# Token logits with the weight columns stationary and the pixels streaming, in a GroupNorm, dynamic-filter and quantised-convolution kernel

## What was changed

The 20 weight columns, padded with zeros to 32, become the stationary operand, and the 196 pixels of an image stream. The four images of a chunk write to four groups of 32 partitions of one PSUM tile. ScalarE copies that tile (128 x 196) to SBUF, and two TensorE transposes of 98 pixels each give the logits with pixels on the partitions. VectorE then reads 20 of each 32 columns.

```diff
-        wd_t = sb("wd_t", [P, NL])
+        wd_t = sb("wd_t", [P, PART])
+        lg_rows = sb("lg_rows", [P, PX])
...
-        logits = front_ps[0:HPX, 0:2 * HB * NL]
+        lg_ps = front_ps[:, 0:PX]
+        lg_turned = front_ps[0:HPX, 2 * P:4 * P]
...
                 for i in range(HB):
                     pe.wait_ge(g_ready, HB * c + i + 1)
-                    for h in range(2):
-                        o = (HB * h + 2 * (i % 2) + i // 2) * NL
-                        tokens = cols(g_sb, c, i, PX)[:, h * HPX:(h + 1) * HPX]
-                        mm = pe.matmul(logits[:, o:o + NL], tokens, wd_t[:], start=True, stop=True)
+                    o = PART * (2 * (i % 2) + i // 2)
+                    mm = pe.matmul(lg_ps[o:o + PART, :], wd_t[:], cols(g_sb, c, i, PX), start=True, stop=True)
+                mm.then_inc(lg_ready, 1)
+
+            def turn_logits(c):
+
+                if not exists(c):
+                    return
+                pe.wait_ge(lg_taken, c + 1)
+                for h in range(2):
+                    mm = pe.transpose(lg_turned[:, h * P:(h + 1) * P], lg_rows[:, h * HPX:(h + 1) * HPX], ident[:])
                 mm.then_inc(logits_ready, 1)
...
             moments(0, 2)
+            turn_logits(0)
             moments(0, 3)
             token_logits(1)
...
             pe.matmul(fits_ps, q_fits[:], q_fits[:], start=True, stop=True).then_inc(fits_ps_ready, 1)
+            turn_logits(1)
             keep_warm(6)
...
-                convolve(c - 3, 26, 34)
+                convolve(c - 3, 26, 28)
+                turn_logits(c + 2)
+                convolve(c - 3, 28, 34)
                 turn_probabilities(c + 1)
...
+            def take_logits(c):
+
+                if not exists(c):
+                    return
+                act.wait_ge(lg_ready, c + 1)
+                if c >= 1:
+                    act.wait_ge(logits_ready, c)
+                act.copy(lg_rows[:], lg_ps).then_inc(lg_taken, 1)
+
...
             normalise(0)
             mean_and_bias(0)
+            take_logits(0)
             scale_weights(2)
             normalise(1)
             exponentials(0)
             scale_weights(0)
+            take_logits(1)
             scale_weights(1)
             high_parts(0)
             take_rows(0)
...
                 if c % 2:
                     own_tap(c)
                 take_conv(c - 3, 0)
+                take_logits(c + 2)
                 take_rows(c + 1)
...
-            lv = logits.rearrange("p (r k) -> p r k", k=TAPS)
+            lv = lg_turned.rearrange("p (b n) -> p b n", n=PART)[:, :, 0:NL].rearrange("p b (h k) -> p b h k", k=TAPS)
```

More of the change, by code:

```diff
@@ L163, in build @@
         g_ready, logits_ready = sem("g_ready"), sem("logits_ready")
+        lg_ready, lg_taken = sem("lg_ready"), sem("lg_taken")
         mx_ready, dif_ready, ex_ready = sem("mx_ready"), sem("dif_ready"), sem("ex_ready")
@@ L367, in _ @@
             pe.wait_ge(wdt_ready, 1)
+            pe.wait_ge(zeroed, 1)
             for t in range(KK):
@@ L473, in high_parts @@
                 if c == 0:
-                    act.wait_ge(zeroed, 2)
+                    act.wait_ge(zeroed, 3)
                 act.copy(parts[c % 2][:, :, :, 0, 0:NL].bitcast(F32R),
@@ L713, in taps_maximum @@
                 dve.wait_ge(logits_ready, c + 1)
-                dve.tensor_reduce(mx[c % 2][:], lv, AX.X, ALU.max).then_inc(mx_ready, 1)
+                dve.tensor_reduce(mx[c % 2][:].rearrange("p (b h) -> p b h", h=HEADS), lv, AX.X, ALU.max).then_inc(mx_ready, 1)
             def shifted_logits(c):
@@ L720, in shifted_logits @@
                 dve.wait_ge(mx_ready, c + 1)
-                dve.tensor_tensor(dif[c % 2][:], lv, mx[c % 2][:].unsqueeze(2).to_broadcast([HPX, ROWS, TAPS]),
+                dve.tensor_tensor(dif[c % 2][:].rearrange("p (b h) k -> p b h k", h=HEADS), lv,
+                                  mx[c % 2][:].rearrange("p (b h) -> p b h", h=HEADS).unsqueeze(3).to_broadcast(
+                                      [HPX, 2 * HB, HEADS, TAPS]),
                                   ALU.subtract).then_inc(dif_ready, 1)
@@ L850, in fixed_zeros, with part_zeros @@
             def fixed_zeros():
+                dve.memset(wd_t[:, NL:PART], 0.0).then_inc(zeroed, 1)
+            def part_zeros():
                 for t in parts:
@@ L862, in _ @@
             mean_squares(0, 0)
+            fixed_zeros()
             dve.wait_ge(wdt_ps_ready, 1)
-            dve.tensor_copy(wd_t[:], turn_ps[:, 0:NL]).then_inc(wdt_ready, 1)
+            dve.tensor_copy(wd_t[:, 0:NL], turn_ps[:, 0:NL]).then_inc(wdt_ready, 1)
             negative_mean(0, 0)
@@ L882, in _ @@
             mean_squares(0, 3)
-            fixed_zeros()
+            part_zeros()
             taps_maximum(0)
```

## The program it belongs to

```python
def _L0_conv_ref(x, W_weight):          # T = 8 frames, H = 4 heads, K = 5 taps
    xt = x.reshape(n, T, c, h, w).transpose(1, 0, 3, 4, 2).reshape(T, B, c)
    w_logits = jnp.einsum('tbc,oc->tbo', xt, W_weight).reshape(T, B, H, K)
    weights = jax.nn.softmax(w_logits, axis=-1)
    xpad = jnp.pad(xt, ((PAD_L, 0), (0, 0), (0, 0)))
    windows = jnp.stack([xpad[k:k + T] for k in range(K)], axis=-1)
    win = windows.reshape(T, B, H, R, K)
    out = jnp.einsum('tbhrk,tbhk->tbhr', win, weights).reshape(T, B, c)
...
x = x + _L0_conv_ref(_gn(x), L0_conv_W_weight)
x = x + _L1_conv_ref(_gn(x), L1_conv_weight, L1_conv_bias, L1_conv_delta, L1_conv_coded)
```

## Where the time went without the edit

| what | value |
|---|---|
| device time, median of 3 | 142.57 us (142.21 to 143.38) |
| span of the profiled execution | 139.7 us |
| TensorE matmul busy | 112.5 us, 81% |
| VectorE busy | 105.1 us, 75% |
| GpSimd busy | 72.0 us, 52% |
| ScalarE busy | 58.0 us, 42% |
| TensorE clock granted, mean | 0.872 of full |
| chain that ended last | VectorE 41%, TensorE 38%, ScalarE 5% |
| VectorE busy from 60 to 80 us | 18.58 of 20.00 us |
| TensorE busy from 60 to 80 us | 18.77 of 20.00 us |

### Profiler output for the unedited kernel

One profiled execution on the slowest core, in us unless ns is written; L12 is line 12 of the kernel. 1 busy time (PEld: TensorE's weight loads), 2 busy tenths in 40 slices (PEclk: granted clock), 3 DMA queues, 4 the chain that ended last, 5 costly groups with the idle time before them and its releaser, 6 DMA issues.

```text
span 139.7 us, 1985 instructions
## 1 busy us (share of the span) xinstructions
PE 112.5 (81%) x628; PEld 105.6 (76%) x628; DVE 105.1 (75%) x280; ACT 58.0 (42%) x145; POOL 72.0 (52%) x90
## 2 busy tenths in 40 slices
PE   0358999678984866899969989997929997999990
PEld 0348998477883745899869979996919986999980
DVE  0439834795899969999997999999895799823221
ACT  0306846413407364525645763652553260455000
POOL 6035133053468089339928996691996770545000
PEclk9999999965595555599995999999986999999997
DMA  4858830000000000001001003101001110103311
GB/s 128 253 157 219 224 110 0 2 0 0 5 0 0 0 2 0 2 5 57 0 9 56 0 0 115 62 0 57 5 0 57 57 57 7 57 0 114 121 57 57
DMA packets 9178, 7.18 MB, mean 51 GB/s; under 512 B 826, under 2 KB 9038, under 8 KB 9166
## 3 DMA queue, kind: packets, MB, share of 16 engines
q1 hardware_dynamic: 8720, 7.01, 16.7%
q10 hardware_dynamic: 446, 0.01, 0.2%
HBM read 3.81 MB, written 3.21 MB: 50 GB/s over the span
## 4 chain that ended last, share of the span: by engine, by line
DVE 41%; PE 38%; ACT 5%; issue 5%; DMA 4%; POOL 2%; ACTq 1%; DVEq 0%
PE conv_ps L321 17%; DVE prod L778 10%; PE front_ps L277 6%; PE tap_ps L311 5%; DVE st L665 5%; DVE pr L741 4%; DVE parts L758 4%; DMA bias_sb<-in_L_conv_bias_dram 4%; ACT own L509 3%; DVE q L810 3%; DVE x_sb L778 3%; PE turn_ps L263 2%; PE turn_ps L292 2%; DVE std L750 2%; PE conv_ps L328 2%
## 5 line engine op out<-in xcount | busy, mean ns | idle before, releaser
L321 PE MATMUL conv_ps<-q,w_hi 128*128 128x364 f32 (+1 forms) x144 | 50.9, 353 | 0.2 <-DVE q L810 0.2
L321 PE MATMUL conv_ps<-q,w_lo 128*128 128x364 f32 (+1 forms) x144 | 49.6, 345 | 0.0
L616 POOL TENSOR_TENSOR x_sb<-x_sb,prod 128x784 f32<-128x784 f32 (+3 forms) x26 | 39.9, 1541 | 9.2 <-DVE x_sb L778 4.7
L597 POOL TENSOR_TENSOR rstd<-ve,neg_half 128x4 f32<-128x4 f32 x16 | 17.6, 1099 | 34.7 <-DVE ve L705 34.7
L321 PEld LDWEIGHTS conv_ps<-q,w_hi 128*128 128x128 f32 x144 | 28.8, 200 | 0.6 <-DVE q L810 0.6
L321 PEld LDWEIGHTS conv_ps<-q,w_lo 128*128 128x128 f32 x144 | 29.0, 201 | 0.0
L311 PE MATMUL tap_ps<-rows,sel 128*128 128x392 f32 (+1 forms) x64 | 22.1, 425 | 5.4 <-DVE x_sb L778 3.6
L494 ACT ACTIVATE u<-x_sb,sh,scl 128x196 f32<-128x196 f32 x32 | 15.7, 554 | 19.4 <-POOL sh L605 19.4
L665 DVE BATCH_NORM_STATS2 st<-x_sb 128x6 f32<-128x196 f32 x64 | 18.4, 347 | 3.1 <-DMA x_sb<-in_x_dram 1.7
L311 PEld LDWEIGHTS tap_ps<-rows,sel 128*128 128x128 f32 x64 | 13.2, 234 | 8.1 <-DVE x_sb L778 4.3
L435 ACT ACTIVATE g_sb<-x_sb,sh,rstd 128x196 f32<-128x196 f32 x32 | 15.0, 542 | 7.5 <-POOL sh L605 7.5
(11 more groups left out here) (76 smaller groups left out, 131.3 us busy)
## 6 DMA issues: line engine op xcount, KB each, us to landing
x_sb<-in_x_dram SPq DMA_DIRECT2D x8, 392.0 KB, 3.8
out_dram<-x_sb SPq DMA_DIRECT2D x16, 196.0 KB, 2.5
wc_raw<-in_L_conv_weight_dram SPq DMA_DIRECT2D x1, 576.0 KB, 4.7
wd_raw<-in_L_conv_W_weight_dram ACTq DMA_DIRECT2D x1, 10.0 KB
delta_sb<-in_L_conv_delta_dram ACTq DMA_DIRECT2D x1, 0.5 KB
coded_sb<-in_L_conv_coded_dram ACTq DMA_DIRECT2D x1, 0.5 KB
bias_sb<-in_L_conv_bias_dram ACTq DMA_DIRECT2D x1, 0.5 KB
```

Source lines behind the costliest of these rows:

```text
L321: return pe.matmul(o, weights[:, dy * KS + dx, :], q[:, pair, r0 + dy - 1:r1 + dy - 1, c0 + 2 * (dx - 1):c1 + 2 * (dx - 1)], **flags)
L597: pool.tensor_tensor(s[:], ve[g][i][:], neg_half[:], ALU.pow).then_inc(rstd_ready[g], 1)
L616: pool.tensor_tensor(xs, xs, prod[c % 2][j][:, f * PX:CW], ALU.add).then_inc(added, 1)
```

## Expected

VectorE was taken as nearly always busy mid-kernel, with logits on the chain only in the prologue and first iteration. 142.6 + 0.9 (prologue) - 1.0 (first iteration) + 1.2 (odd iterations) gave about 143.7 us, range 141.2 to 147.0.

## On the chip

Change in run time: +1.3%.

The changed kernel took 144.43 us (median; 143.75 to 144.75) where the kernel before took 142.39: a ratio of 1.0133, interval 1.0089 to 1.0177. Measured again beside a later set of runs it took 143.48 us (141.77 to 145.08, twelve executions) against 142.47. The two pairs of medians lie 2.0 and 1.0 us apart, the two intervals reach from nothing to 2.5 us, and one kernel's executions scatter by as much. The change made the kernel no faster; how much slower it made it is known no better than that.

A forecast was written before the change was run, and what follows sets the result against it.

The forecast's parts named there:

- the four column groups run side by side: New logits matmuls on TensorE: four of 196 columns overlap, roughly 0.8 us at low clock, 0.4 at high; three to one.
- the prologue loses 0.9 us: Prologue: matmul, ScalarE copy, then transposes put off the first softmax and the turned probabilities by about 0.9 us.
- The first iteration gives back 1.0: First iteration, where the logits bound: the change gives back about 1.0 us.
- only the odd iterations lose, 0.4 us each, since a 1.05 us wait absorbs the rest: Odd iterations: copy behind own_tap stalls TensorE; the wait before the moments absorbs most; 0.4 us remains, 1.2 over three.

## Looking back

### Why the prediction was near, and which steps missed

The forecast was 143.7 us within 141.2 to 147.0, and slower as the likelier side; the changed kernel took 144.43, and 143.48 when measured again.

Two causes of about the same size ate what the shorter logits gave: a wait, and a longer stretch at the low clock. The prediction had the wait, which it put on the slow side, and not the clock.

The wait: the change inserts a hop between two runs of work on TensorE, the copy by ScalarE, and TensorE, which works in order, stands in front of the transposes until that copy is done: 9.2 us over six waits in the loop. Such a wait alone, put into the kernel before with a copy that nothing reads, made it 143.78 us, a ratio of 1.0132 (1.0061 to 1.0204). The clock: with a few matmuls that compute nothing ("filler") behind the logits of iterations 0 to 2, to keep TensorE busy, the changed kernel stood at 1.0019; with that filler and the copy moved forward in ScalarE's program, so that TensorE did not wait for it, at 0.9812; with the copy moved forward and no filler, at 0.9993. So removing the wait is worth 2.1%, and the filler 1.8%.

Below, a stretch runs from the start of one chunk's logits to the start of the next chunk's.

The step "the four column groups run side by side" held. Two matmuls of 128 columns took 1.03 us at the low clock, so four of 196 one after another would be about 3.2; the changed kernel took 0.88 us for a chunk at that clock and 0.54 at the high one, where the eight records last 329 ns or more each and all start within about 0.2 us. The Trainium skill, "TensorE: Matmul & The Clock Gate", section "Measured speedup vs the span model", has 2.38 times for three column tiles; the trace agrees with it in kind, at 3.6 times for four, measured against that estimate.

The step "the prologue loses 0.9 us" missed. ScalarE's copy of the first probabilities began at 19.85 before and 20.38 after, and 0.45 of that is a DMA that landed later ahead of everything. The shorter logits paid for the copy and the transposes almost exactly; the prediction counted their added latency and not what they took off the same path. "The first iteration gives back 1.0" was 1.3: that copy of the next chunk came 13.79 us after the first before, and 12.45 after.

The step "only the odd iterations lose, 0.4 us each, since a 1.05 us wait absorbs the rest" missed most, in two ways. It looked only at own_tap as the thing in front of the copy. In iteration 4, an even one, ScalarE first waits for GpSimd, scales two pairs and takes a convolution result, and TensorE stood there 2.42 us, against 1.09 in iterations 3 and 5 each. And it priced a wait at its own length. Behind that wait TensorE worked at a granted clock of 0.51, the 1.2 GHz level, from 82 to 88 us, and the stretch from the logits of chunk 6 to those of chunk 7 took 14.54 us where it had taken 10.91. With the transposes moved behind the turned probabilities it took 10.81, at a clock of 1.00. In a second trace of the changed kernel a wait of 2.46 us at the same place was followed by about 3.4 us at the low clock, and the stretch took 13.41 us at a mean clock of 0.87. The Trainium skill, "TensorE: Matmul & The Clock Gate", section "HAM oscillation — how this bites in real kernels", says of waits for DMA between short groups of matmuls that they make the clock fall again and the next group start slow. The trace agrees in kind for a wait for another engine, with 0.51 behind the 2.42 us wait; behind the 1.09 us wait of iteration 3 the clock stayed at 1.00.

The second cost was not in the prediction at all. From chunk 4 to chunk 5 the stretch went from 12.48 to 14.73 us at a granted clock of 0.57 instead of 0.70, and in the second trace of the changed kernel it took 15.16 us at 0.55. Moving the transposes did not help it (15.52 us at 0.55). TensorE had less to do there than before: the logits of a chunk had been 2.7 us at that clock and were now 0.9. The wait in this stretch, 2.46 us in iteration 2, held back little by itself: the probabilities were turned 4.5 us behind the start of the logits, and 4.6 before, when TensorE had to wait for VectorE there. Filler in iterations 0 to 2 alone brought the stretch to 12.21 us at 0.70. Four filler matmuls per iteration in iterations 1 and 2 and the copy moved forward brought it to 11.55 us, and that kernel took 138.37 us, a ratio of 0.9723 (0.9662 to 0.9784), where the copy moved forward alone was at 0.9993. The same filler took the kernel before only to 0.9942 (0.9902 to 0.9981). So most of this cost came with the change, and at most a small part was there already.

That the sum came out near is thus partly luck: three losses of 0.4 us and a prologue of 0.9 were forecast, and 2.25 and 3.63 us of loss met a gain of 1.75 that was not foreseen either. That gain, in the stretch from chunk 5 to chunk 6, is a clock effect too: before, TensorE's clock was 0.52 from 73 to 76.5 us, behind an idle gap of 1.05 us ahead of the moments; in the changed kernel TensorE had no gap there and the stretch ran at 1.00. In all four traces with a full wait for the copy this spell at the low clock lies in the stretch from chunk 6 to chunk 7, and in all six where the wait is absent, or 2.3 us or less in all, in the one before. So the wait moved the spell as much as it lengthened it: the two stretches together took 24.15 us before, 26.03 and 24.40 in the two traces of the changed kernel, and 23.18 with the transposes moved.

Two things stay open. How much the change costs is known no better than between nothing and 2.5 us. And why the high clock returned near 59 us in the kernel before and near 64 in the changed one was shown only as far as adding work brings it forward; two traces of the changed kernel and one of every other don't say how often it happens.

### What to carry to other kernels

When a matmul's result must go through another engine before TensorE can go on with it, place the second half where the copy is surely done, or have the copy taken before the other engine's unrelated waits; look at every iteration's queue in front of the copy, not at one. A change that makes TensorE's work cheaper in a stretch at the low clock can lengthen that stretch: read the granted clock per stage in both traces before believing a saving. Here the shorter logits were worth 2.2% once the wait and the thin stretch were both dealt with (0.9723, against 0.9942 for the kernel before with the same filler), and nothing or less without.

### What the runs showed of the hardware that was not expected

Four float32 matmuls with 32 stationary columns each, writing to four groups of 32 partitions, took 0.54 us together for 196 columns each at the high clock, with records of at least 329 ns that overlap nearly fully. A wait of 2.42 us on TensorE came with a loss of 3.6 us in the stretch around it, with six microseconds at half clock behind it; in a second execution a wait of 2.46 us came with 2.5 us of loss and about 3.4 us at half clock. And work that computes nothing, about 2 us of filler in each of two iterations, made the changed kernel with the copy moved forward 2.7% faster (0.9993 to 0.9723).
